# Another order of the cross-attention layer, with ScalarE copying two of each quad's five turned tiles

**Profiler page.** One profiled execution on the slowest core, in us unless ns is written; L12 is line 12 of the kernel. 1 busy time (PEld: TensorE's weight loads), 2 busy tenths in 40 slices (PEclk: granted clock), 3 DMA queues, 4 the chain that ended last, 5 costly groups with the idle time before them and its releaser, 6 DMA issues.

```text
span 441.2 us, 7032 instructions
## 1 busy us (share of the span) xinstructions
PE 419.9 (95%) x2652; PEld 274.6 (62%) x2652; DVE 270.1 (61%) x502; ACT 244.7 (55%) x515; POOL 228.0 (52%) x245
## 2 busy tenths in 40 slices
PE   8999999999999999999999999996989799998997
PEld 5644664566555656555556665563869577774697
DVE  2766736586884587467666738523676666665454
ACT  3854555565558267465556406576453867575443
POOL 5687101047884799345665538674332746467010
PEclk9999999999999999999999999999799999998999
DMA  7700000000000100000001010002001000000001
GB/s 238 244 0 3 1 1 0 1 0 1 1 0 1 37 1 0 1 0 1 1 1 48 1 36 2 1 0 71 1 1 28 23 0 3 1 0 1 1 1 48
DMA packets 8144, 8.88 MB, mean 20 GB/s; under 512 B 560, under 2 KB 6384, under 8 KB 8112
## 3 DMA queue, kind: packets, MB, share of 16 engines
q1 hardware_dynamic: 8112, 8.45, 6.1%
HBM read 7.92 MB, written 0.52 MB: 19 GB/s over the span
## 4 chain that ended last, share of the span: by engine, by line
PE 83%; DVE 10%; ACT 4%; issue 2%; DVEq 0%
PE PV L802 12%; PE ST L773 10%; PE ST L392 6%; PE M L750 5%; PE ST L775 3%; PE ST L894 3%; PE ST L848 2%; PE ST L922 2%; PE ST L726 2%; ACT PT L1568 2%; PE ST L728 2%; PE ST L950 2%; PE M L835 2%; PE DEN L910 2%; PE DEN L816 2%
## 5 line engine op out<-in xcount | busy, mean ns | idle before, releaser
L1932 DVE TENSOR_REDUCE maxw<-M 128x1 f32<-128x512 f32 x128 | 83.7, 687 | 32.9 <-PE M L750 32.5
L1524 ACT ACTIVATE PT<-ST 128x1024 f32<-128x1024 f32 x64 | 65.6, 1026 | 24.1 <-PE ST L775 24.1
L1354 POOL TENSOR_TENSOR psums<-psums,PT 128x1024 f32<-128x1024 f32 x32 | 76.4, 2389 | 2.5
L1350 POOL TENSOR_TENSOR psums<-PT 128x1024 f32<-128x1024 f32 x16 | 38.2, 2390 | 75.9 <-ACT PT L1524 75.7
L773 PE MATMUL ST<-R 64*128 64x512 f32 x384 | 74.2, 413 | 0.7 <-DVE R L1967 0.5
L802 PE MATMUL PV<-PT,V 128*64 128x512 f32 x256 | 58.7, 599 | 0.0
L1373 POOL TENSOR_TENSOR PT<-PT,maxw 128x512 f32<-128x512 f32 x32 | 33.7, 1055 | 47.7 <-DVE maxw L1980 42.5
L750 PE MATMUL M<-R 64*128 64x512 f32 x128 | 54.6, 438 | 0.1
L773 PEld LDWEIGHTS ST<-R 64*128 64x128 f32 x384 | 42.2, 184 | 13.7 <-ACT PT L1524 8.8
L1568 ACT ACTIVATE PT<-ST,maxw 128x154 f32<-128x154 f32 x92 | 34.5, 398 | 24.9 <-DVE maxw L1973 24.9
L802 PEld LDWEIGHTS PV<-PT,V 128*64 128x64 f32 x256 | 16.9, 136 | 35.3 <-issue 35.1
(11 more groups left out here) (304 smaller groups left out, 886.3 us busy)
## 6 DMA issues: line engine op xcount, KB each, us to landing
Wo<-in_wo SPq DMA_DIRECT2D x2, 512.0 KB, 6.7
xnT<-in_xT SPq DMA_DIRECT2D x2, 256.0 KB, 3.5
psums<-in_sel SPq DMA_DIRECT2D x1, 512.0 KB, 5.0
X<-in_x SPq DMA_DIRECT2D x1, 512.0 KB, 7.6
w<-in_w SPq DMA_DIRECT2D x2, 256.0 KB, 8.0
PT<-in_wq SPq DMA_DIRECT2D x1, 512.0 KB, 8.4
PT<-in_wk SPq DMA_DIRECT2D x1, 512.0 KB, 8.7
PT<-in_wv SPq DMA_DIRECT2D x1, 512.0 KB, 9.2
```

What stands on the lines that cost most here:

```text
L1350: ins = pool.tensor_tensor(u, p[:, 0], p[:, 1], ALU.add)
L1354: ins = pool.tensor_tensor(u, u, p[:, c], ALU.add)
L1524: act.activation(PT1[:, g % 2, c], bank(("st", g, c))[:, :, :], ACT.Exp, scale=HD ** -0.5).then_inc(att.exp, 1)
L1932: dve.tensor_reduce(maxw[:, g % 2, 0, at:at + 1], take()[:, :], AX, ALU.max, negate=True).then_inc(m_free, 1)
```

**Starting point.**

| what | value |
| --- | --- |
| time, median of 3 runs | 441.77 us (440.38 to 442.28) |
| time of the profiled execution | 442.98 us |
| its span | 441.2 us |
| mean granted PE clock | 0.988 |
| PE busy | 419.9 us, 95% |
| DVE busy | 270.1 us, 61% |
| ACT busy | 244.7 us, 55% |
| POOL busy | 228.0 us, 52% |
| chain that ended last: PE / DVE / ACT / issue | 83% / 10% / 4% / 2% |

**Task.**

```python
def _attn(xq, xc, Wq, Wk, Wv, Wo, bo):
    B, N, _ = xq.shape
    S = xc.shape[1]
    q = (xq @ Wq).reshape(B, N, HEADS, D_HEAD)
    k = (xc @ Wk).reshape(B, S, HEADS, D_HEAD)
    v = (xc @ Wv).reshape(B, S, HEADS, D_HEAD)
    scores = jnp.einsum('bnhd,bshd->bhns', q, k) * D_HEAD ** (-0.5)
    attn = jax.nn.softmax(scores, axis=-1)
    out = jnp.einsum('bhns,bshd->bnhd', attn, v).reshape(B, N, HEADS * D_HEAD)
    return out @ Wo + bo

def _geglu_ff(x, Wp, bp, Wf, bf):
    h = x @ Wp + bp
    a, gate = jnp.split(h, 2, axis=-1)
    return a * gelu(gate) @ Wf + bf

x = _attn(_ln(x, g1, b1), _ln(x, g1, b1), Wq1, Wk1, Wv1, Wo1, bo1) + x   # self attention
x = _attn(_ln(x, g2, b2), context, Wq2, Wk2, Wv2, Wo2, bo2) + x          # cross attention
x = _geglu_ff(_ln(x, g3, b3), Wp, bp, Wf, bf) + x
```

**Patch.** PE's program of the cross layer gets another order: key_features(1) goes ahead of scores_q(0, 2), denominators(15) to the end of self attention, weigh_q(c - 2) between scores_q(c, 0) and scores_q(c, 1), each key_features(c + 1) and turn3 ahead of the turned tiles or of the third scores, the output pieces into quad 5 alone, and gated(0) ahead of weigh_q(6). The programs of ACT, DVE and POOL follow. The turned tiles 1 and 3 of each quad are copied out by ACT (copy_turn), the parts 0, 2 and 4 still by DVE, and the waits of turn_q and weigh_q on those copies are split over two semaphores.

```diff
--- before.py
+++ after.py
@@ -192,6 +192,7 @@
         wqk_full, wqk_set = sem("wqk_full"), sem("wqk_set")
         g_full, g_hi, g_lo = sem("g_full"), sem("g_hi"), sem("g_lo")
         sq_full, nmax_set, expq_done, invq_set, scaled = (sem(k) for k in ("sq_full", "nmax_set", "expq_done", "invq_set", "scaled"))
+        tq_copied = sem("tq_copied")
         tq_full, tq_read = sem("tq_full"), sem("tq_read")
         wq_full, wq_read = sem("wq_full"), sem("wq_read")
         pad_set = sem("pad_set")
@@ -901,7 +902,10 @@
                     if n < 2:
                         pe.wait_ge(*((att.pvs, NPAIR), (rec_done, B))[n])
                     else:
-                        pe.wait_ge(tq_read, n - 1)
+                        if i in (0, 3):
+                            pe.wait_ge(tq_copied, 2 * c + (i == 3))
+                        else:
+                            pe.wait_ge(tq_read, 3 * c + {1: 0, 2: 1, 4: 2}[i])
                     u = turnq_bank(c, i)
                     if i < TB:
                         pe.wait_ge(scaled, TB * c + i + 1)
@@ -915,7 +919,8 @@
                 b, first = heads_of(c)
                 if c == 0:
                     pe.wait_ge(va_done[1], TB)
-                pe.wait_ge(tq_read, 5 * (c + 1))
+                pe.wait_ge(tq_read, 3 * (c + 1))
+                pe.wait_ge(tq_copied, 2 * (c + 1))
                 u = claim3(("wq", c), wq_read, c + 1)
                 for k in range(4):
                     w = (first + k) * HD
@@ -1065,6 +1070,7 @@
                         open_three()
                         scores_q(0, 0)
                         scores_q(0, 1)
+                        key_features(1)
                         scores_q(0, 2)
                     if g == 3:
                         hidden(1, 0)
@@ -1079,66 +1085,62 @@
                             hidden(1, 1)
                     if g == 14:
                         key_features(0)
+                    if g == 15:
+                        denominators(15)
 
             def cross_attention():
 
                 scores_q(0, 3)
-                denominators(NPAIR - 1)
                 weight_products(1)
-                key_features(1)
                 for c in range(1, QUADS):
-                    if c == 4:
-                        turn_q(c - 1, 0, 1)
-                        key_features(c + 1)
                     scores_q(c, 0)
-                    scores_q(c, 1)
                     if c >= 2:
                         weigh_q(c - 2)
-                    if c == 7:
-                        turn3(3, 0)
-                    if c != 4:
-                        turn_q(c - 1, 0, 1)
-                        if c + 1 < QUADS:
-                            key_features(c + 1)
+                    scores_q(c, 1)
+                    if c + 1 < QUADS:
+                        key_features(c + 1)
+                    if c == 5:
+                        piece_out(2, 0, 0)
+                    turn_q(c - 1, 0, 1)
                     if c == 1:
                         spread_inverse(1, 0)
                     if c == 2:
                         piece_out(1, 1, 0)
-                    if c == 6:
-                        piece_out(2, 0, 2)
+                    if c == 3:
+                        turn3(2, 1)
+                    if c == 5:
+                        piece_out(2, 0, 1)
+                    if c == 7:
+                        turn3(3, 0)
                     scores_q(c, 2)
                     turn_q(c - 1, 2)
                     if c == 1:
                         spread_inverse(1, 1)
+                        spread_inverse(1, 2)
                     if c == 2:
                         piece_out(1, 1, 1)
-                    if c == 3:
-                        turn3(2, 1)
                     if c == 5:
-                        piece_out(2, 0, 0)
-                    if c == 6:
-                        piece_out(2, 0, 3)
+                        piece_out(2, 0, 2)
                     scores_q(c, 3)
                     turn_q(c - 1, 3, 4)
                     if c == 1:
-                        spread_inverse(1, 2)
                         spread_inverse(1, 3)
                     if c == 2:
                         piece_out(1, 1, 2)
                         piece_out(1, 1, 3)
                     if c == 5:
-                        piece_out(2, 0, 1)
+                        piece_out(2, 0, 3)
 
             self_attention()
             cross_attention()
+            gated(0)
             weigh_q(QUADS - 2)
             turn_q(QUADS - 1, 0, 1)
-            gated(0)
+            gated(1)
             turn_q(QUADS - 1, 2, 3, 4)
-            gated(1)
+            gated(2)
             weigh_q(QUADS - 1)
             loaded("wf")
-            gated(2)
             gated(3)
             out_last(0)
             out_last(1)
@@ -1377,16 +1379,15 @@
             for c in range(QUADS):
                 if c == 3:
                     normal(2, 1, X)
+                if c == 6:
+                    normal(3, 0, X)
                 for qt in range(TB):
                     scale_q(c, qt)
-                    if c == 6 and qt == 1:
-                        normal(3, 0, X)
                     if c == 4 and qt == 1:
                         pool.wait_ge(xc_done[2], 2)
                         add_bias(2, "bo2", 1)
-                    if c == 7 and qt == 1:
-                        pool.wait_ge(xc_done[3], 1)
-                        add_bias(3, "bf", 0)
+            pool.wait_ge(xc_done[3], 1)
+            add_bias(3, "bf", 0)
             for half in range(2):
                 pool.wait_ge(xc_done[3], half + 2)
                 add_bias(3, "bf", 1, half)
@@ -1568,6 +1569,14 @@
                     ins = act.activation(PX[:, c % 2, qt, k, 0:S], u[:, k // 2, (k % 2) * S:(k % 2 + 1) * S], ACT.Exp,
                                          bias=nmax[:, c % 2, qt, k:k + 1], accum_out=psumq[:, c % 2, qt, k:k + 1])
                 ins.then_inc(expq_done, 1)
+
+            def copy_turn(c, i):
+
+                act.wait_ge(tq_full, 5 * c + i + 1)
+                if i == 1 and c >= 1:
+                    act.wait_ge(wq_full, c)
+                act.activation(PK[:, :, i * P:(i + 1) * P], turnq_bank(c, i).rearrange("p (k n) -> p k n", k=4),
+                               ACT.Copy).then_inc(tq_copied, 1)
 
             def weighted_q(c):
 
@@ -1632,32 +1641,32 @@
             def cross_attention():
 
                 exponentials_q(0, 0)
+                key_features(1)
                 exponentials_q(0, 1)
                 exponentials_q(0, 2)
                 weighted(NPAIR - 1)
+                inverse_guess(1)
                 exponentials_q(0, 3)
-                inverse_guess(1)
                 weight_products(1)
-                key_features(1)
                 for c in range(1, QUADS):
                     if c == 3:
                         root(2, 1)
-                    if c == 4:
-                        key_features(c + 1)
+                    if c == 6:
+                        root(3, 0)
                     exponentials_q(c, 0)
-                    exponentials_q(c, 1)
                     if c >= 2:
                         weighted_q(c - 2)
-                    if c != 4 and c + 1 < QUADS:
+                    exponentials_q(c, 1)
+                    if c + 1 < QUADS:
                         key_features(c + 1)
+                    copy_turn(c - 1, 1)
+                    if c == 3:
+                        scale_features(2, 1)
                     if c == 7:
                         scale_features(3, 0)
                     exponentials_q(c, 2)
-                    if c == 6:
-                        root(3, 0)
-                    if c == 3:
-                        scale_features(2, 1)
                     exponentials_q(c, 3)
+                    copy_turn(c - 1, 3)
                     if c == 4:
                         leading_weights("wp", Wk, wp)
 
@@ -1723,9 +1732,11 @@
             scale_features(1, 0)
             self_attention()
             cross_attention()
-            weighted_q(QUADS - 2)
             act.preload_act_table_set("gelu_and_others")
             gate(0)
+            weighted_q(QUADS - 2)
+            copy_turn(QUADS - 1, 1)
+            copy_turn(QUADS - 1, 3)
             gate(1)
             weighted_q(QUADS - 1)
             gate(2)
@@ -2065,58 +2076,55 @@
 
                 maxima_q(0, 0)
                 maxima_q(0, 1)
+                key_features(1)
+                inverse_q(0, 0)
                 maxima_q(0, 2)
-                inverse_q(0, 0)
                 inverse_q(0, 1)
+                inverse_q(0, 2)
                 maxima_q(0, 3)
-                inverse_q(0, 2)
                 inverse(1)
                 inverse_split(1)
-                key_features(1)
                 for c in range(1, QUADS):
-                    if c == 4:
-                        inverse_q(c - 1, 3)
-                        key_features(c + 1)
+                    inverse_q(c - 1, 3)
```

(36 more changed lines are left out.)

**Effect.** The kernel now needs 2.3% more time.

| | before | after |
| --- | --- | --- |
| time, median | 441.52 us (440.38 to 442.28, 4 runs) | 451.49 us (449.93 to 452.76, 4 runs) |
| ratio | | 1.0226, 95% interval 1.0184 to 1.0269 |
| profiled execution | 442.98 us | 450.82 us |
| its span | 441.2 us | 449.0 us |
| PE busy | 419.9 us | 420.1 us |

The account below looks back on a forecast made before the run. PE was taken to bound the cross layer, with only its waits and the clock lost behind them winnable. The terms 3 + 1 + 2 + 1.5 - 1.5 = 6 us gave 435.8 us, range 430.5 to 441.0.

Parts of the forecast that it names:

- The step for the start of the layer: Start of the cross layer: making low key features earlier wins 3 us of a 3.8 us wait, plus 1 us of clock.
- The clock term: Start of the layer, where the clock fell to 0.71 and 0.61: 1 us counted of about 1.9 us lost.
- The step for the quads: In the quads: two of five copies off DVE and turn3 earlier win 2 us of PE's waits and idle time.
- The step for ScalarE's copies: In the quads: sixteen 0.6 us copies mostly fit ACT's idle time; those between exponentials may give back 1.5 us.
- The step for the end: End of the layer: gated(0) fills weigh_q(6)'s 1.9 us wait, winning 1.5 us; some may return waiting for gated(0)'s features.
- The strongest way to a slower kernel: ACT's copies delay exponentials freeing PE's banks and earlier turn3 awaits the layer norm: 446 us; chance of slower 0.08.

**Why the prediction was wrong.**

**What happened.** The forecast was 435.8 us, from 441.8; the measured time was 451.5 us, slower by a ratio of 1.0226 (1.0184 to 1.0269). The main cause is the new order of the cross layer, not the engine that copies: with the new order and VectorE copying everything, the kernel was still slower by 1.0190 (1.0159 to 1.0221), 8.4 of the 10.0 us. With the old order and ScalarE copying tiles 1 and 3 it was slower by 1.0074, 3.3 us.

**The largest single part** is one move: weighing an earlier quad ahead of the scores of tile 1 instead of behind them. Undone alone in the changed kernel it gives back 6.3 us (ratio 1.0083 against 1.0226), of which some 4 to 5 us remain in the executions whose granted clock was no higher than the changed kernel's. Undone in the new order with VectorE copying it gives 3.1 us (1.0121 against 1.0190). Done alone in the kernel before it costs 3.5 us (1.0079). In the old order PE has made the scores of two tiles when it begins its 2.9 us of weighing, and DVE and ACT take maxima and exponentials of both meanwhile. In the new order they have one tile, and VectorE then stood idle for 3.1 us until the weighing and the scores of tile 1 were done. Tile 1 then goes through a chain that TensorE can't cover: scores 1.06 us, maxima 0.81, exponentials 1.31, key features 0.58, copy of tile 0 0.68, maxima 0.70 and exponentials 1.60 of tile 2, maxima of tile 3 0.68, and the copies of the last turned tiles, for which the next weighing waits. A quad with 10.0 us of PE work took 13.97 us; with the weighing behind, the same work took 11.85 us in one quad and 12.52 us in another.

**The step for the start of the layer (3 us of a wait, 1 us of clock) was right in kind and too large.** The wait of 3.8 us for the low key features went, but between 305 and 316 us PE now waited 0.4, 0.7 and 1.5 us ahead of scores for exponentials and 0.9 us for a copy of a turned tile. From 299.8 us to the first weighing of the layer PE was idle for 3.9 us instead of 5.8. That weighing began at 320.6 us instead of 324.1, but 1.1 us of this is the scores of tile 1, which now come behind it, so by this estimate the start gave some 2.5 us and not 4. The clock term was about right in size and not clean: the mean granted clock of that stretch was 0.92 instead of 0.86, and the dip to 0.71 and 0.61 did not go away but came once more, at 0.66 in one window of five microseconds, behind a window in which PE was busy for only 2.9 of 5 us.

**The step for the quads (+2 us) failed, and it sets the result.** It took the 2.2 us that PE waited for DVE's copies, and the 6.0 us in which it was idle among 72, as the room that a new order could win from, and never asked what that order would lay bare. PE's waits show only what the old order had not hidden. What it had hidden, a chain through three engines, is in no such row. Even the waits were no room: 1.8 of the 2.2 us stood in one place, between quads 3 and 4, and in the changed kernel PE waited 2.1 us at that place for the low part of the layer norm. To see the chain, one has to follow a tile from its scores to the next weighing and lay PE's work of the new order beside it. Between the third and the sixth weighing PE was idle for 7.9 us instead of 1.2. Taking two of five copies off VectorE did not help, since VectorE was busy for only 22.3 of those 44.8 us: copying everything itself in the new order made no measurable difference.

**The step for ScalarE's copies (1.5 us back) was too small, and partly right on the mechanism.** A busy share of 45.7 of 72 us says that 9.6 us of copies fit, not that each is done when it is wanted. ScalarE's copy of tile 3 stood behind 1.6 us of exponentials that had nothing to do with it, and PE waited 2.2 us for it in two quads. With the copy moved ahead of those exponentials the ratio fell from 1.0226 to 1.0142, 3.7 us, though the intervals just touch (1.0184 and 1.0187), so the size is uncertain. The Trainium skill, in "PSUM — Partial Sum Buffer", section "Engine vs sequencer instructions", calls the queues of ScalarE, VectorE and GpSimd strictly first in, first out; the trace agrees: tile 3 was turned by 362.1 us, and the copy began at 364.87 us, right behind the exponentials that precede it in the program. In the old order, too, PE waited for the copies themselves (2.5 us ahead of turned tiles, 1.3 and 3.3 us ahead of weighings).

**The step for the end (+1.5 us) failed.** The first product of the feed-forward, gated(0), filled the wait of 1.9 us, but itself waited 3.2 us for its low features, made by DVE behind the last tile's maxima; the prediction had named such a wait without a size. From the sixth weighing to the end the changed kernel took 52.6 us instead of 48.7, with 1.1 us of it work that the new order had put behind that weighing. With the weighing of quad 6 and two turned tiles put back ahead of gated(0) the kernel gained nothing (1.0256 against 1.0226, intervals overlapping); the wait turned into one of 4.2 us ahead of the weighing. That kernel kept another part of the change: the transposes of the last layer norm and the making of its low features came later in quad 7 than before. Whether this holds up the end was not tried.

**The strongest way to a slower kernel, as put, missed the mechanism.** It had ScalarE's copies delay the exponentials that free PE's banks, and the transposed norm hold PE, with a time of 446 us. The copies alone do take the old order to 445.5 us, but that closeness is luck: there PE waited for the copies themselves, and its wait ahead of scores for exponentials stayed at 1.3 us. In the changed order that wait was 2.9 us, and as much with VectorE copying everything. The transposes of the norm waited 0.9 us instead of 1.1. The way that counted, the weighing ahead of the scores, was not named, and it would have been enough to price it: 2.9 us of PE work moved from a place where it covered DVE and ACT to one where it holds them up.

**What stays open.** With the weighing back, 3.7 us of loss remain (1.0083), although the first weighing began 3.1 us earlier than in the kernel before, so by this estimate some 7 us lie in the rest of the order. The output pieces gathered in quad 5 are not it (put back alone 1.0267); with them, the end and the weighing put back the ratio was 1.0094, no better than with the weighing alone. By exclusion, what is left is mainly the place of the next quad's key features and of the turned tiles and their copies among the scores. With the weighing back, PE was idle for 5.0 us between the third and the sixth weighing, where the kernel before had 1.2: 1.4 us ahead of each of two weighings for ScalarE's copy of tile 3, 0.5 and 1.2 us for VectorE's copy of tile 0, which stands behind the low key features on VectorE, and 0.6 us ahead of an output piece. The engine that copies is not the reason for the first two: with VectorE copying everything, the same weighings waited 1.3 us each, for exponentials. No kernel with the old places of key features and turned tiles in the new order was tried.

**What to carry to other kernels.**

A list of waits prices only what the present order leaves bare: before PE's long step is moved, follow one tile through the other engines, and see how many tiles those engines have in hand while the step runs. An order that lets the busiest engine do its long step with two tiles in flight was worth more here than two copies fewer on the engine behind it (3 to 5 us against no clear difference). A copy that is handed to a less busy engine is priced by what stands ahead of it in that engine's program, not by its free share: the place of one 0.6 us copy seems to have been worth 3.7 us in the new order, where the choice of the engine for two copies made no clear difference.

The Trainium skill, in "Perfetto Trace Analysis", section "Optimization Strategy", advises to find what ends a gap and make that start sooner. The first gap here agrees in part: with its dependency made sooner the wait of 3.8 us went, though TensorE's idle time ahead of the first weighing fell by only 1.9 us. The whole change adds that gaps must be looked for anew in the order that results: the trace of the changed kernel had 7.9 us of idle time where 1.2 had been.

**What was not expected.**

ScalarE's and VectorE's copies are no fixed sum: ScalarE's copies cost 3.3 us in the old order (1.0074), made no clear difference in the new one (1.0226 with ScalarE's, 1.0190 with VectorE's, intervals overlapping), and none with the weighing put back (1.0083 against 1.0121, overlapping too). The parts of the order did not add up either: putting back the pieces of batch 0 gave nothing, since TensorE's idle time fell by 1.7 us in quad 6 and rose by 1.8 us in quad 5. Putting back the end gave nothing either.

The clock need not fall at such a gap. In the profiled execution with the weighing back, PE was busy for 4.4, 3.1 and 3.3 us in the three windows of five around the same place, and the granted clock stayed at 1.00 in all of them. It did not always: the mean granted clock was 1.00 in four of that kernel's nine executions, with 444.6 to 445.0 us, and 0.988 to 0.992 in the other five, with 445.2 to 448.9 us. The windows of the profiled execution:

```profile
305.00:310.00 5.00, 4.36 (x29) 3.49 (x27) 3.52 (x7) 4.21 (x21) 1.73 (x3) 1.00 0.04 11
310.00:315.00 5.00, 3.12 (x15) 1.85 (x14) 3.58 (x6) 2.12 (x8) 2.34 (x4) 1.00 0.00 0
315.00:320.00 5.00, 3.28 (x22) 2.96 (x22) 4.93 (x7) 2.96 (x17) 1.36 (x2) 1.00 0.00 2
```
